# GpSimd makes the selection matrices of a graph kernel's max pooling, in place of VectorE

## The chip, the cores and the metric

The kernel runs on one core of one Trainium2 chip. The metric is the device time of one execution in microseconds (us), with all eight graphs computed in it. A core has five engines with instruction queues of their own: TensorE (PE in the profile; its weight loads are PEld), VectorE (DVE), ScalarE (ACT), GpSimd (POOL) and SyncE (SP), which here issues the transfers. Each works strictly in the order of its queue, and they meet through semaphores.

## The reference

Eight graphs of 1024 nodes with 128 features and a 0/1 adjacency matrix pass through four residual layers:

```python
h = relu(layernorm(x)); x = x + attention(h, adj)      # 4 heads, masked softmax, Wo, layernorm
h = relu(layernorm(x)); x = x + gated_gnn(h, adj)      # 3 rounds: A^T (h W_i), GRU cell
h = relu(layernorm(x)); x = x + max_pool_gnn(h, adj)   # max over the first 25 neighbours of each node
h = relu(layernorm(x)); x = x + two_convs(h, adj)      # mean over neighbours, elu
```

The change touches the third layer. For every node it takes the elementwise maximum of the features of its first 25 neighbours, in order of index:

```python
vals, idx = jax.lax.top_k(jnp.where(mask, -jnp.arange(N), -inf), 25)
feats = jnp.where((vals > -inf)[..., None], h[idx], -inf)
agg = feats.max(axis=2)           # max with 0 where a node has at most 25 neighbours
```

## The kernel before

**Turns.** Work on three graphs overlaps. Stages named `a_` do attention and the gated layer of one graph, `b_` the pooling and the convolutions of the graph before it, `c_` the first normalisation of the graph after it. A turn does one of each. There are ten turns: one with `c` alone, one with `a` and `c`, six in a loop with all three, one with `a` and `b`, one with `b` alone. So seven turns have both `a` and `b`. All engines meet at a barrier between turns.

**The order** within a turn is written out by hand in `order_of`, as one list of stages. Every engine walks through this one list and issues its own part of each stage, so a stage that waits on an engine holds what stands behind it there, of whichever graph.

**Pooling by slots.** The neighbours of a node are numbered within each tile of 128 source nodes. `b_rank` stores in `edgeT` a number for each edge: 2k+1 for the k-th neighbour within the tile. Slot i (0 to 47) stands for tile i // 6 and neighbour number i % 6. Its selection matrix `onehot` is 128 x 1024, f16, and holds 1 where `edgeT` equals that number. TensorE multiplies the features (their high and their low f16 part) by it into two half banks of the PSUM tile `G`, four matmuls in all, and VectorE takes the maximum with `uT` for each half. The few nodes with more than six neighbours in a tile are done later in `b_extra`, which makes its own matrices on VectorE.

**Buffers.** `onehot` has two buffers, and `G` is a ring of three half banks. On VectorE the stage `b_slot` i first makes the matrix of slot i+1, which needs that TensorE has finished slot i-1, and then takes the two maxima of slot i:

```python
def b_slot(i):
    if i + 1 < TILES * FIXED:
        if i:
            wait_filled(dve, f"slot{i - 1}_{HALVES - 1}")
        set_onehot(i + 1)
```

**Where the slots stand.** Slot 0 comes before the attention. Slots 1 to 36 are spread over the 35 attention steps; one step is the scores of one head for 128 nodes (line 708), masking with the row's minimum on VectorE (line 1012), the exponential on ScalarE (line 513), and eight transposes with their copies (lines 721 and 524). Slots 37 to 47 stand between the end of the attention and the gated layer:

```python
order += [("a_rinv",), ("a_edge", 0), ("b_slot", 37), ("a_edge", 1), ("a_edge", 2), ("a_edge", 3),
          ("b_slot", 38), ("a_y",), ("a_edge", 4), ("a_stats", 0), ("a_edge", 5), ("a_edge", 6), ("a_edge", 7),
          ("a_maxdeg",), ("b_slot", 39), ("b_slot", 40), ("a_ynorm",), ("b_slot", 41), ("b_slot", 42),
          ("a_gain",), ("a_stats", 1), ("b_slot", 43), ("b_slot", 44), ("a_affine", 0), ("b_slot", 45),
```

Here `a_stats` 0 and `a_ynorm` normalise the attention's output, `a_gain` adds it to x, `a_stats` 1 and `a_affine` make the normalised input of the gated layer.

**GpSimd before the change** does little: the inverse standard deviations (`rstd_of`, lines 444 and 447), one addition for each graph (`a_beta`, line 454), and two reductions over partitions, `partition_all_reduce`, in `b_counts` (line 471: how many slots each tile needs) and in `a_maxdeg` (line 466: the largest degree).

Of the kernel before, what the change touches and what calls it, by code (L numbers as in the profile page):

```python
# [21 lines left out]
TILES = NODES // P  # L22
# [3 lines left out]
HALVES = NODES // HALF  # L26
# [7 lines left out]
FIXED = 6  # L34
# [89 lines left out]
def program(nc, A, out):  # L124
# [3 lines left out]
    ALU = mybir.AluOpType  # L128
# [4 lines left out]
    with ctx:  # L133
        def sb(name, shape, dt):
            return ctx.enter_context(nc.sbuf_tensor(name, shape, dt))

        def sem(name):
            s = ctx.enter_context(nc.semaphore(name))
            sems.append(s)
            return s  # L140
# [26 lines left out]
        slotnum = sb("slotnum", [P, SLOTS + 1], f32)  # L167
# [51 lines left out]
        edgeT = sb("edgeT", [P, TILES, NODES], f16)  # L219
        onehot = sb("onehot", [P, 2, NODES], f16)  # L220
# [57 lines left out]
        onehot_ready = sem("onehot_ready")  # L278
# [79 lines left out]
        def stages(block, following, ahead, graph):  # L358
# [7 lines left out]
            def halves(j):  # L366

                return slice(j * HALF, (j + 1) * HALF), slice(j * PER_HALF, (j + 1) * PER_HALF)
# [4 lines left out]
            def place_of(name):  # L373

                w, i = TURN[name]
                bank = i % RINGS[w]
                return BANKS[w][:, bank, :], i // RINGS[w], filled[w][bank], drained[w][bank]

            def wait_filled(eng, name):
                bank, before, full, _ = place_of(name)  # L380
                eng.wait_ge(full, before + 1)
                return bank

            def wait_drained(eng, *names):
                for name in names:
                    _, before, _, empty = place_of(name)
                    eng.wait_ge(empty, before + 1)

            def is_drained(ins, name):
                ins.then_inc(place_of(name)[3], 1)  # L390
# [48 lines left out]
            @block.gpsimd  # L439
            def _(pool):  # L440
                def rstd_of(w, n):

                    pool.wait_ge(meanvar_ready[w], TILES * (n + 1))
                    nc.gpsimd.tensor_scalar(rstd[w][:, :], meanvar[w][:, :, 1], EPS, None,
                                            op0=ALU.add).then_inc(var_ready[w], 1)
                    pool.wait_ge(var_ready[w], n + 1)
                    nc.gpsimd.tensor_tensor(rstd[w][:, :], rstd[w][:, :], minus_half[:, :],
                                            op=ALU.pow).then_inc(rstd_ready[w], 1)

                for stage in ORDER:  # L450
                    if stage == ("a_beta",):

                        pool.wait_ge(x_loaded, 16)
                        nc.gpsimd.tensor_tensor(ax[:, :, :], ax[:, :, :],
                                                rows[:, BETA:BETA + 1, :].to_broadcast([P, TILES, DIM]),
                                                op=ALU.add).then_inc(beta_added, 1)
                    elif stage[0] == "b_stats":
                        rstd_of(1, stage[1])
                    elif stage[0] == "a_stats":
                        rstd_of(0, stage[1])  # L460
                    elif stage[0] == "c_stats":
                        rstd_of(2, 0)
                    elif stage == ("a_maxdeg",):

                        pool.wait_ge(edge_ready, TILES + 1)
                        nc.gpsimd.partition_all_reduce(maxdeg_all[:, :], maxdeg[:, :], P,
                                                       bass.bass_isa.ReduceOp.max).then_inc(maxdeg_ready, 1)
                    elif stage == ("b_counts",):

                        wait_drained(pool, "counts")  # L470
                        nc.gpsimd.partition_all_reduce(slots_all[:, :], slots_f[:, :], P,
                                                       bass.bass_isa.ReduceOp.max).then_inc(slots_known, 1)
# [172 lines left out]
            def _(pe):  # L645
                def fill(name):
                    bank, before, _, empty = place_of(name)
                    if before:
                        pe.wait_ge(empty, before)
                    return bank  # L650
# [311 lines left out]
            def _(dve):  # L962
                small = [0]

                def link(ins):

                    small[0] += 1
                    ins.then_inc(dve_small, 1)
                    dve.wait_ge(dve_small, small[0])
# [190 lines left out]
                def b_first():  # L1160

                    link(nc.vector.memset(uT[:, :], 0.0))
                    set_onehot(0)

                def set_onehot(i):

                    if i % FIXED == 0:
                        wait_drained(dve, *(f"rank_{i // FIXED}_{j}" for j in range(HALVES)))
                    nc.vector.tensor_scalar(onehot[:, i % 2, :], edgeT[:, i // FIXED, :],  # L1169
                                            slotnum[:, i % FIXED:i % FIXED + 1], None,  # L1170
                                            op0=ALU.is_equal).then_inc(onehot_ready, 1)

                def b_slot(i):
                    if i + 1 < TILES * FIXED:
                        if i:
                            wait_filled(dve, f"slot{i - 1}_{HALVES - 1}")
                        set_onehot(i + 1)
                    for j in range(HALVES):
                        half, name = halves(j)[0], f"slot{i}_{j}"
                        if i:  # L1180
                            wait_drained(dve, f"slot{i - 1}_{j}")
                        is_drained(nc.vector.tensor_tensor(uT[:, half], uT[:, half], wait_filled(dve, name),  # L1182
                                                           op=ALU.max), name)
# [63 lines left out]
                for stage in ORDER:  # L1247
# [41 lines left out]
                    elif name == "a_limit":  # L1289
                        a_limit()  # L1290
                    elif name == "b_stats":
                        mean_and_var(1, args[0], x)
                    elif name == "b_affine":
                        b_affine(*args)
                    elif name == "b_counts":
                        b_counts()
                    elif name == "b_table":
                        b_table()
                    elif name == "b_first":
                        b_first()  # L1300
                    elif name == "b_slot":
                        b_slot(*args)
                    elif name == "b_extra":
                        b_extra()
                    elif name == "b_pool":
                        b_pool()
                    elif name == "b_degree":
                        b_degree()
                    elif name == "b_cgather":
                        b_cgather(*args)  # L1310
                    elif name == "b_conv":
                        b_conv(*args)
                    elif name == "b_cnatural":
                        if args[0] < CONVS - 1:
                            low_of(low, high, args[1], f"cnat{args[0]}_{args[1]}", high_ready, 5 + HALVES * args[0])
                        else:
                            add_to(h, x, args[1], f"cnat{args[0]}_{args[1]}")
# [50 lines left out]
```

## Time and profile before

| | us |
|---|---|
| median of 3 runs | 2352.84 |
| lowest and highest run | 2351.51, 2366.0 |
| span of the profiled execution | 2359.0 |

The page gives no other time of the profiled execution than its span from first to last instruction, which lies 6.2 us (0.3%) over the median and within the runs shown.

| engine | busy us | share of the span | instructions |
|---|---|---|---|
| TensorE, matmuls | 1817.5 | 77% | 13430 |
| VectorE | 1612.1 | 68% | 3328 |
| ScalarE | 1363.1 | 58% | 2353 |
| GpSimd | 111.7 | 5% | 147 |

The selection matrices are 384 VectorE instructions (48 for each of 8 graphs) of 486 ns in the mean, 186.6 us of busy time in all. The shares are means over stages in which different engines are the limit. The duration of an instruction includes what it overlaps with its neighbours, so from the timeline one reads how far apart two instructions start, and in brackets how long the engine stood idle before one and who released it.

### The profile page before, as it was taken

To read this page: it belongs to the slowest core of one execution; us is meant where nothing else is said; L and a number is where in the kernel's file an instruction comes from. 1 tells how busy PE (TensorE), PEld (TensorE's weight loads), DVE (VectorE), ACT (ScalarE), POOL (GpSimd) and SP (SyncE) were. 2 spreads that over 40 slices of the span, in tenths; PEclk is the share of its full clock that TensorE was granted. 3 is DMA by queue.
4 is the path that set the end of the run, shared out by engine and by line. 5 is a ranking of instruction groups with operands and counts; after the bars stand their busy time and mean duration, and the time that the engine had idled before them with its cause. 6 is when DMAs were issued, how large, how long until landed. Compare 5 with 4: busy or idle time off the path is not lost. (4 is left out here: it accounts for less than half of the span.)

```text
span 2359.0 us, 37432 instructions
## 1 busy us (share of the span) xinstructions
PE 1817.5 (77%) x13430; PEld 992.8 (42%) x13430; DVE 1612.1 (68%) x3328; ACT 1363.1 (58%) x2353; POOL 111.7 (5%) x147
## 2 busy tenths in 40 slices
PE   3747798867967679796895968969597878969665
PEld 2533454434533345344551444534353444534212
DVE  3534599556974569865895648966598558966683
ACT  3964686447853478545892458835685458934301
POOL 1000000000000000000000000010000000000000
PEclk7979799888987889898996979989798989989897
DMA  3100310012100121002100031000310012000000
GB/s 107 46 10 1 90 39 8 10 55 55 37 10 1 54 55 37 8 3 80 48 19 10 1 87 41 19 10 1 101 45 1 10 57 62 27 1 1 27 1 10
DMA packets 47513, 75.72 MB, mean 32 GB/s; under 512 B 3904, under 2 KB 29760, under 8 KB 46272
## 3 DMA queue, kind: packets, MB, share of 16 engines
q1 hardware_dynamic: 47296, 72.90, 10.6%
q8 instruction: 128, 2.10, 0.4%
q14 instruction: 89, 0.73, 0.1%
HBM read 43.52 MB, written 4.19 MB: 20 GB/s over the span
## 5 line engine op out<-in xcount | busy, mean ns | idle before, releaser
L1182 DVE TENSOR_TENSOR uT<-uT,G 128x512 f32<-128x512 f32 x768 | 494.4, 687 | 31.2 <-PE G L840 31.1
L839 PE MATMUL G<-onehot,high 128*128 128x512 f16 x776 | 325.2, 419 | 191.1 <-DVE onehot L1169 124.7
L1012 DVE CUSTOM_DVE_ANT_0 masked<-AB,edge 128x1024 f32<-128x1024 f32 x256 | 313.1, 1223 | 97.7 <-PE AB L708 97.7
L513 ACT ACTIVATE prob<-masked,negmax 128x1024 f32<-128x1024 f32 x256 | 293.0, 1145 | 99.8 <-DVE negmax L1012 99.1
L840 PE MATMUL G<-onehot,low 128*128 128x512 f16 x776 | 321.5, 414 | 0.0
L721 PE MATMUL AB<-ident,prob 128*128 128x128 f32 x2048 | 283.0, 283 | 36.1 <-ACT probT L524 33.8
L721 PEld LDWEIGHTS AB<-ident,prob 128*128 128x128 f32 x2048 | 235.9, 145 | 121.5 <-ACT prob L513 66.6
L524 ACT ACTIVATE probT<-AB 128x512 f32<-128x512 f32 x512 | 274.8, 585 | 8.2 <-PE AB L721 8.0
L839 PEld LDWEIGHTS G<-onehot,high 128*128 128x128 f16 x776 | 77.2, 99 | 425.3 <-DVE onehot L1169 203.7
L1169 DVE TENSOR_SCALAR onehot<-edgeT,slotnum 128x1024 f16<-128x1024 f16 x384 | 186.6, 486 | 1.3 <-DVE attU L1034 0.2
L671 PE MATMUL AB<-edge,ahigh 128*128 128x512 f16 x384 | 156.3, 407 | 36.0 <-DVE alow L1108 24.6
L708 PE MATMUL AB<-stack 128*128 128x512 f16 x512 | 155.8, 386 | 9.6 <-DMA stack<-probT 8.6
L671 PE MATMUL AB<-edge,alow 128*128 128x512 f16 x384 | 155.7, 405 | 0.0
L571 ACT ACTIVATE stack<-AB,half_b 128x512 f32<-128x512 f32 x144 | 96.6, 686 | 88.0 <-PE AB L798 88.0
L736 PE MATMUL O<-probT,v 128*32 128x128 f32 x4096 | 140.2, 278 | 0.8 <-ACT probT L524 0.8
L481 ACT ACTIVATE h<-x,shift_b,rstd_b 128x128 f32<-128x128 f32 x128 | 52.5, 480 | 143.1 <-DVE shift_b L982 143.1
L736 PEld LDWEIGHTS O<-probT,v 128*32 128x32 f32 x4096 | 106.0, 111 | 41.2 <-issue 40.9
L798 PE MATMUL AB<-attU,wgate 128*128 128x512 f16 x432 | 112.2, 385 | 3.8 <-ACT edgeT L585 3.2
L798 PE MATMUL AB<-ahT,whh 128*128 128x512 f16 x432 | 112.3, 388 | 0.0
L671 PE MATMUL G<-edge,high 128*128 128x512 fp8e4 x256 | 98.7, 385 | 10.4 <-DVE low L1071 9.8
L840 PEld LDWEIGHTS G<-onehot,low 128*128 128x128 f16 x776 | 80.9, 104 | 42.5 <-issue 7.3
L671 PE MATMUL G<-edge,low 128*128 128x512 fp8e4 x256 | 98.6, 385 | 0.0
(161 smaller groups left out, 2591.7 us busy)
## 6 DMA issues: line engine op xcount, KB each, us to landing
raw<-in_adj_dram SPq DMA_DIRECT2D x64, 512.0 KB, 3.5
stack<-probT SPq DMA_DIRECT2D x128, 128.0 KB, 2.4
edge<-ahead SPq DMA_DIRECT2D x8, 1024.0 KB, 6.6
ah<-in_x_dram SPq DMA_DIRECT2D x8, 512.0 KB, 4.2
ax<-in_x_dram SPq DMA_DIRECT2D x8, 512.0 KB, 8.3
out_dram<-h SPq DMA_DIRECT2D x8, 512.0 KB, 3.2
rows<-in_rows_dram SPq DMA_DIRECT2D x1, 320.0 KB, 3.8
wih<-in_wihT_dram SPq DMA_DIRECT2D x1, 192.0 KB, 2.5
```

The source lines that it names most:

```text
L513: nc.scalar.activation(prob[:, s % 2, :], masked[:, s % 2, :], ACT.Exp, scale=-1.0, bias=negmax[:, s:s + 1], accum_out=rowsum[:, s:s + 1])\
L524: nc.scalar.activation(probT[:, (s - 1) % RING, j * PER_HALF:(j + 1) * PER_HALF, :], in_tiles(PT[:, j, :]), ACT.Copy).then_inc(probT_ready ...
L671: last = nc.tensor.matmul(bank, part[:, t, :], mask[:, t, halves(j)[0]], start=(t == 0 and i == 0), stop=(t == TILES - 1 and i == 1))
L708: last = nc.tensor.matmul(S[:, halves(j)[0]], qs[:, hd, t * P:(t + 1) * P], ks[:, hd, halves(j)[0]], start=True, stop=True)
L721: last = nc.tensor.transpose(PT[:, j, t * P:(t + 1) * P], prob[:, s % 2, m * P:(m + 1) * P], ident[:, :])
L736: last = nc.tensor.matmul(O[HEAD * hd:HEAD * (hd + 1), 0:P], v[:, m, HEAD * hd:HEAD * (hd + 1)], probT[:, (t * HEADS + hd) % RING, m, :], ...
L798: last = nc.tensor.matmul(bank, w, src, start=(k == 0), stop=(k == len(passes) - 1))
L839: nc.tensor.matmul(bank, high[:, t, :], hot[:, half], start=True, stop=False)
L840: return nc.tensor.matmul(bank, low[:, t, :], hot[:, half], start=False, stop=True)
L1012: nc.vector.tensor_tensor_reduce(out=masked[:, s % 2, :], in0=S[:, :], in1=barred[:, s // HEADS, :], scale=-1.0, scalar=3.0e38, op0=ALU.ad ...
L1169: nc.vector.tensor_scalar(onehot[:, i % 2, :], edgeT[:, i // FIXED, :], slotnum[:, i % FIXED:i % FIXED + 1], None, op0=ALU.is_equal).then_ ...
L1182: is_drained(nc.vector.tensor_tensor(uT[:, half], uT[:, half], wait_filled(dve, name), op=ALU.max), name)
```

## The change

`set_onehot` moves from the VectorE program to the GpSimd program, where it is called at the same stages of the list: matrix 0 at `b_first`, matrix i+1 at `b_slot` i. The operation, its data, the two buffers and the counting of `onehot_ready`, on which TensorE waits, stay as they are.

```diff
                 for stage in ORDER:
-                    if stage == ("a_beta",):
+                    if stage[0] == "b_first":
+                        set_onehot(0)
+                    elif stage[0] == "b_slot" and stage[1] + 1 < TILES * FIXED:
+                        set_onehot(stage[1] + 1)
+                    elif stage == ("a_beta",):
...
+                def set_onehot(i):
+
+                    if i >= 2:
+                        wait_filled(pool, f"slot{i - 2}_{HALVES - 1}")
+                    if i % FIXED == 0:
+                        wait_drained(pool, *(f"rank_{i // FIXED}_{j}" for j in range(HALVES)))
+                    nc.gpsimd.tensor_scalar(onehot[:, i % 2, :], edgeT[:, i // FIXED, :],
+                                            slotnum[:, i % FIXED:i % FIXED + 1], None,
+                                            op0=ALU.is_equal).then_inc(onehot_ready, 1)
...
                 def b_slot(i):
-                    if i + 1 < TILES * FIXED:
-                        if i:
-                            wait_filled(dve, f"slot{i - 1}_{HALVES - 1}")
-                        set_onehot(i + 1)
                     for j in range(HALVES):
```

GpSimd's queue around `a_maxdeg`, in a turn with attention and pooling, before the change. A row is line, operation, output<-inputs, size, and the semaphores waited for; `ISA` without operands is an instruction on GpSimd itself that computes nothing of the kernel:

```order
L444 TENSOR_SCALAR rstd_a<-meanvar_a 128x8 [waits meanvar_ready_a]
L447 TENSOR_TENSOR rstd_a<-rstd_a,minus_half 128x8 [waits var_ready_a]
L466 ISA
L466 ISA maxdeg_all<-maxdeg 128x1 [waits edge_ready]
L444 ISA
L444 TENSOR_SCALAR rstd_a<-meanvar_a 128x8 [waits meanvar_ready_a]
L447 TENSOR_TENSOR rstd_a<-rstd_a,minus_half 128x8 [waits var_ready_a]
```

The same place with the change:

```order
L456 TENSOR_SCALAR onehot<-edgeT,slotnum 128x1024 [waits filled_b1]
L444 TENSOR_SCALAR rstd_a<-meanvar_a 128x8 [waits meanvar_ready_a]
L447 TENSOR_TENSOR rstd_a<-rstd_a,minus_half 128x8 [waits var_ready_a]
L480 ISA
L480 ISA maxdeg_all<-maxdeg 128x1 [waits edge_ready]
L456 ISA
L456 TENSOR_SCALAR onehot<-edgeT,slotnum 128x1024 [waits filled_b0]
L456 TENSOR_SCALAR onehot<-edgeT,slotnum 128x1024 [waits filled_b2]
L456 TENSOR_SCALAR onehot<-edgeT,slotnum 128x1024 [waits drained_b0,drained_b2,filled_b1]
L456 TENSOR_SCALAR onehot<-edgeT,slotnum 128x1024 [waits filled_b0]
L444 TENSOR_SCALAR rstd_a<-meanvar_a 128x8 [waits meanvar_ready_a]
L447 TENSOR_TENSOR rstd_a<-rstd_a,minus_half 128x8 [waits var_ready_a]
```

The matrices of slots 40 to 43 now stand behind the reduction and its two `ISA` rows and ahead of the second normalisation's `rstd_a`.

VectorE's queue behind `maxdeg`, with the change (slots 39 and 40, then `a_ynorm`, then slot 41):

```order
L1136 TENSOR_REDUCE maxdeg<-outdeg 128x1 [waits edge_ready]
L1183 TENSOR_TENSOR uT<-uT,G 128x512 [waits filled_b1,drained_b2]
L1183 TENSOR_TENSOR uT<-uT,G 128x512 [waits filled_b2,drained_b0]
L1183 TENSOR_TENSOR uT<-uT,G 128x512 [waits filled_b0,drained_b1]
L1183 TENSOR_TENSOR uT<-uT,G 128x512 [waits filled_b1,drained_b2]
L996 SCALAR_TENSOR_TENSOR shift_a<-meanvar_a,rstd_a 128x8 [waits rstd_ready_a]
L1183 TENSOR_TENSOR uT<-uT,G 128x512 [waits filled_b2,drained_b0]
```

One `onehot` row ahead of each pair of `uT` rows has left this queue; the maxima of slot 40 still stand ahead of `shift_a`.

## Rows read from the trace of the kernel before

**Rows 1.** Windows, whole core: start:end, length, busy time of each engine, TensorE clock granted

```profile
586.00:646.00 60.00, 58.41 (x600) 34.98 (x599) 58.91 (x110) 53.81 (x91) 0.00 (x0) 1.00 0.11 37
676.00:706.00 30.00, 16.49 (x53) 6.11 (x54) 22.28 (x61) 9.87 (x22) 5.23 (x5) 0.72 0.07 18
```

**Rows 2.** Timeline, VectorE, steady attention (steps 7 to 32): start us, us, engine, line

```profile
580.69 1.23 DVE L1012 CUSTOM_DVE_ANT_0 masked<-AB,edge 128x1024 f32<-128x1024 f32 x1 [2.44 <-PE AB L708]
...
602.89 0.49 DVE L1169 TENSOR_SCALAR onehot<-edgeT,slotnum 128x1024 f16<-128x1024 f16 x1
603.28 1.28 DVE L1182 TENSOR_TENSOR uT<-uT,G 128x512 f32<-128x512 f32 x2
...
656.33 1.22 DVE L1012 CUSTOM_DVE_ANT_0 masked<-AB,edge 128x1024 f32<-128x1024 f32 x1 [0.51 <-PE AB L708]
```

**Rows 3.** Timeline, VectorE, attention of the turn without pooling

```profile
111.23 1.23 DVE L1012 CUSTOM_DVE_ANT_0 masked<-AB,edge 128x1024 f32<-128x1024 f32 x1 [1.97 <-PE AB L708]
...
122.32 1.22 DVE L1012 CUSTOM_DVE_ANT_0 masked<-AB,edge 128x1024 f32<-128x1024 f32 x1 [1.97 <-PE AB L708]
```

**Rows 4.** Timeline, GpSimd, around `a_maxdeg` of the same turn

```profile
677.53 1.70 POOL L447 TENSOR_TENSOR rstd_a<-rstd_a,minus_half 128x8 f32<-128x8 f32 x1
685.05 1.14 POOL L466 PARTITION_ALL_REDUCE maxdeg_all<-maxdeg  x1 [5.82 <-issue]
693.01 0.26 POOL L444 TENSOR_SCALAR rstd_a<-meanvar_a 128x8 f32<-128x8 f32 x1 [6.83 <-issue]
```

**Rows 5.** Timeline, VectorE and one TensorE row, from the first statistics to the gated layer

```profile
680.04 0.16 DVE L982 SCALAR_TENSOR_TENSOR shift_a<-meanvar_a,rstd_a 128x8 f32<-128x8 f32 x1
...
683.46 1.23 DVE L1042 TENSOR_TENSOR ah<-ah,rows 128x1024 f32<-128x1024 f32 x1
...
687.54 0.62 DVE L977 BATCH_NORM_AGGREGATE meanvar_a<-stats_a 128x2 f32<-128x6 f32 x8
...
688.59 0.61 PE L839 MATMUL G<-onehot,high 128*128 128x512 f16 x1 [5.14 <-DVE onehot L1169]
...
689.42 0.63 PE L839 MATMUL G<-onehot,high 128*128 128x512 f16 x1
...
695.08 0.17 DVE L982 SCALAR_TENSOR_TENSOR shift_a<-meanvar_a,rstd_a 128x8 f32<-128x8 f32 x1 [3.76 <-POOL rstd_a L447]
```

**Rows 6.** Groups of GpSimd instructions, shapes apart: count, busy us, mean ns

```profile
L454 POOL TENSOR_TENSOR ax<-ax,rows 128x1024 f32<-128x1024 f32 x8 | 19.1, 2393 | 61.8 <-issue 50.2 <-DMA ax<-in_x_dram 11.7
...
L444 POOL TENSOR_SCALAR rstd_b<-meanvar_b 128x8 f32<-128x8 f32 x16 | 3.9, 241 | 720.8 <-DVE meanvar_b L977 720.8
...
L309 POOL MEMSET ones_row<- 128x1024 f16 x1 | 1.0, 951 | 0.0
L311 POOL MEMSET slotnum<- 128x1 f32 x26 | 0.9, 98 | 0.0
```

**Rows 7.** Timeline, VectorE beside a long GpSimd instruction, two turns

```profile
539.89 2.34 POOL L454 TENSOR_TENSOR ax<-ax,rows 128x1024 f32<-128x1024 f32 x1 [7.61 <-issue]
540.10 2.68 DVE L1003 TENSOR_TENSOR probT<-rwide,probT 128x512 f16<-128x512 f32 x1 [0.55 <-ACT probT L505]
...
1111.44 1.28 DVE L989 TENSOR_TENSOR v<-AB,rows 128x512 f32<-128x512 f32 x2
1111.98 2.33 POOL L454 TENSOR_TENSOR ax<-ax,rows 128x1024 f32<-128x1024 f32 x1 [7.08 <-issue]
```

**Rows 8.** Timeline, the start of the turn with pooling alone

```profile
2202.11 0.39 POOL L471 PARTITION_ALL_REDUCE slots_all<-slots_f  x1 [5.79 <-issue]
...
2210.86 0.57 PE L839 MATMUL G<-onehot,high 128*128 128x512 f16 x1
```

**Rows 9.** Chain that ended last, same turn: first and last of 36 such pieces

```profile
2232.80 0.81 DVE uT L1182 x2
...
2288.45 0.88 DVE uT L1182 x2
```

**Rows 10.** Timeline, TensorE, end of attention: slot 38, ahead of `a_y`

```profile
670.36 0.61 PE L839 MATMUL G<-onehot,high 128*128 128x512 f16 x1 [0.25 <-DVE onehot L1169]
```

More of the change, by code:

```diff
@@ L1162, in b_first @@
                     link(nc.vector.memset(uT[:, :], 0.0))
[L1163 to L1171, printed above, removed]
                 def b_slot(i):
-                    if i + 1 < TILES * FIXED:
-                        if i:
-                            wait_filled(dve, f"slot{i - 1}_{HALVES - 1}")
-                        set_onehot(i + 1)
                     for j in range(HALVES):
```

## The prediction

> **What bounds the kernel now.** I read the windows first, to find which engine is the limit where the slots stand; then the timeline of each such stretch; then GpSimd's own rows, since the change makes a nearly idle engine part of the path. In steady attention VectorE is busy 58.9 of 60 us, TensorE 58.4, ScalarE 53.8 [rows 1]: VectorE is the limit, with two engines close behind. In the turn with pooling alone the chain that ended last is nothing but VectorE's maxima, a pair every 1.59 us [rows 9]. Between attention and the gated layer nobody is the limit: VectorE 22.3 of 30, TensorE 16.5 at a mean clock of 0.72 [rows 1]. There a chain is, in the order of the stage list: statistics, `rstd_a` on GpSimd, shift on VectorE, scaling on ScalarE, gain, statistics again. GpSimd's rows there hold the number that decides the forecast: before the reduction it stands 5.82 us in "issue", after it 6.83 us, before any other instruction runs [rows 4]. Neither is a wait for data. Today VectorE works through slots 39 to 44 meanwhile, and the second shift waits 3.76 us for it at the end [rows 5].
>
> **What one matrix costs on GpSimd.** The trace has no such instruction. The nearest rows: the same operation on 8 elements, 0.241 us; a memset of the same 1024 f16 elements, 0.951 us, against 0.098 for one element, so 0.83 ns an element; an addition of two tensors of 1024, 2.393 us [rows 6]. The new instruction reads one tensor and writes one. I take the fixed 0.24 and the memset's slope: 0.24 + 1016 x 0.00083 = 1.1 us. The ends are 0.95 (it cannot be quicker than a memset) and 2.39. The Trainium skill, "GPSIMD Engine Reference", § 3.1, warns of more: ordinary loops there take about 1.8 cycles an element at best, which at 1.2 GHz would make it some 1.5 us as an estimate, plus the dispatch; § 4.1 says that one-input operations run roughly at line rate, about 0.85 us. No run here shows either; the ends above hold both.
>
> **Steady attention.** Removed: one matrix per step. It occupies VectorE for 603.28 - 602.89 = 0.39 us, not its 0.49 of duration [rows 2]. From step 7 to step 32 it is 656.33 - 580.69 = 75.6 us [rows 2], 25 steps of 3.03 or 12.1 for four (in four there are one conversion of fresh adjacency and one copy of a sum); without matrices VectorE could do 12.1 - 1.56 = 10.5. But the turn without pooling, in which VectorE stands idle before each masking, still needs 122.32 - 111.23 = 11.09 us for four [rows 3]. That is the floor of the other engines, and TensorE has four slot matmuls in each step on top. I take 11.45, so 0.65 for four and 4 us for the 25 steps of a turn. The first seven wait on ScalarE's rank copies too; I give them nothing. Bounds: 0 and 6 x 1.56 = 9. GpSimd is no limit here: 1.1 in a step of about 2.9, and its buffer comes free a whole step ahead.
>
> **End of attention.** Slots 32 to 36 follow each other closely, each 0.39 shorter on VectorE; the last attention sums on TensorE stand among them: 1 us. Slot 38 holds TensorE's `a_y` back today, because it waits for its matrix from VectorE until 670.36 [rows 10]; with matrices made ahead it starts behind slot 37, 1 us earlier. Together 2 us a turn.
>
> **The reduction.** Times as in the trace, before those gains. GpSimd ends `rstd_a` at 679.23, the reduction at 686.19, and is free at 693.0 [rows 4]. Matrix 40 now stands behind that: ready at 694.1. TensorE, idle for so long, runs at half clock: after 5 us of idleness it went at 0.43 us a matmul, 0.83 for two [rows 5], so the slot takes 1.7; with a hand-off of 0.2 and 0.7 for the last maximum it is finished at 696.8. Behind it on VectorE is the first shift: 696.8 instead of 680.04, 16.8 late. From there to the gain 3.42 (ScalarE's scaling), as today, while slots 41 and 42 just keep up: 700.2. Gain and statistics take 688.1 - 683.46 = 4.6: 704.9. GpSimd's `rstd_a` 2.3: 707.2, no gap ahead of it any more. But matrix 44 stands behind it, 1.1, its slot 1.7 on TensorE and 0.9 for hand-off and last maximum: 710.9. Only then comes the second shift, instead of at 695.08: **15.8 us late**. About 1 comes back, since slots 45 to 47 are no longer in TensorE's way before the transposes: 15 us a turn. Bounds: 13 (the matrix at 0.95 and TensorE warm) and 20 (at 2.39 each of matrices 40, 42 and 44 adds 1.3).
>
> The Trainium skill, "GPSIMD Engine Reference", § 2.1, puts the first call to a freshly loaded kernel at about 6 us, with no instruction shown; the trace has 5.82 and 6.83. By the page's figure the seven turns would lose some 6 us less; the sum stays with the rows.
>
> **Start of a turn.** The reduction of `b_counts` is followed by the same gap, but matrix 0 is needed only some 10 us later. The long addition stands at its end today and holds a VectorE operation with two SBUF inputs for 2.68 us instead of 0.69 [rows 7]. Now matrices 0 and 1 stand there, 2.2 us together, later or with a gap between: 0.5 us gained a turn. The addition moves behind matrix 4, where a matrix has a step of slack.
>
> **Pooling alone.** A slot takes (2288.45 - 2232.80) / 35 = 1.59 us [rows 9]. Without matrices VectorE needs 1.20; GpSimd 1.1; the loop through two buffers (1.1, plus 1.0 of TensorE and 0.2 of hand-off, for two slots) the same. 36 slots run in this pattern (the other twelve also wait on ranks or on the start): 36 x 0.39 = 14. Matrix 0 is ready at 2202.5 + 7.4 + 1.1 = 2211.0, where TensorE begins today at 2210.86 [rows 8]: nothing lost. I take 13.
>
> **Sum.** A turn: -4 -2 +15 -0.5 = +8.5; seven turns +59.5; pooling alone -13; together **+46 us** on a span of 2359.0, 2%. The median of the runs is 6.2 us below that span; on it the forecast is 2352.8 + 46 = **2399 us**.
>
> **The rivals.**
> - *GpSimd's gap is hidden (faster).* If the gap behind the reduction were not paid by matrix 40, say because the next instruction starts within 1 us, the stall would shrink by 6 and matrix 40 would come at 688; if both gaps went, the stall would be about 2. Then a turn is -4.5, seven -32, with -13: 2308 us. It decides where the stall is below 6.5 us a turn. Against it: the gap stands before the first instruction of another kind here, and the like one at the start of a turn (7.61 [rows 7]), and the queue with the change has the same empty row there. 5%.
> - *Attention gains its full share.* Four steps at 10.5 instead of 11.45 would give 9.4 a turn instead of 4: 2399 - 38 = 2361, within 1%. Against it the 11.09 of the turn without pooling. 12%.
> - *The matrix is slow.* At 1.65 us: 1.7 more in the stall, 1 more at the end of attention, and 36 x (1.65 - 1.20) = 16 in pooling alone: 2399 + 19 + 16 = 2434. At 2.39: 5 and 4 more a turn and 36 x 1.19 = 43: 2505. Nothing but the addition of two inputs speaks for the latter. 18% and 6%.
> - *Contention.* VectorE operations with two SBUF inputs are held by a running GpSimd instruction [rows 7]; the maxima and the masking read one operand from PSUM, like the addition to v, which took 1.28 us for two beside the same instruction and was not held [rows 7]. By the Trainium skill, "SBUF — State Buffer", on the shared port pair, VectorE's fast one-input modes are locked out as well, and the trace agrees with the rest. The eight conversions of fresh adjacency, the copies and the low parts could be held, some 14 a turn, half a matrix each at worst: 7 x 14 x 0.5 = 49, so up to 2448; at a third of that, 2415. 9% that it is over 20.
>
> **Chances.** The forecast's own case has 50%. About 1% is what a measurement of this kernel can tell from no change, so the borders are 2329 and 2376. Faster 5%: the first rival. Within 1% 14%: the second, and some of the forecast's low edge. Slower 81%. Low end 2364 by the second rival, high end 2440 by the slower matrix; 2 in 10 are left out for the hidden gap below, and the two-input speed and full contention above.
>
> **What the profile after would show.** GpSimd `onehot` near 1.1 us, x384. A gap of 6 to 7 us before matrix 40 in each of seven turns, and VectorE idle some 14 us before the second `uT` pair behind `maxdeg`; the distance from `rstd_a` at its start to the second shift 33.4 us instead of 17.6. Four attention steps at 11.45 instead of 12.1. Slots 1.2 us apart in the last turn. The forecast falls if that idle stretch is short, or if `onehot` takes over 1.6 us.

## The result, and the profile after

The change makes the kernel 8% slower: 2547.05 us in the median of 4 runs (2544.04 to 2549.22) against 2352.18 for the kernel before on the same chip, a ratio of 1.081 (95% interval 1.077 to 1.084). That is 195 us more. The forecast was 46 us more, with a range that ended at 2440: the direction was right, the size was a quarter of the measured one.

The page of the kernel after, its span, its busy times, and the two groups around the matrices (line, engine, operation, count | busy us, mean ns | idle before, released by):

```profile
span 2547.4 us, 37440 instructions
...
PE 1843.1 (72%) x13430; PEld 1017.6 (40%) x13430; DVE 1490.0 (58%) x2944; ACT 1361.4 (53%) x2353; POOL 1198.8 (47%) x531
...
L456 POOL TENSOR_SCALAR onehot<-edgeT,slotnum 128x1024 f16<-128x1024 f16 x384 | 1093.0, 2860 | 190.7 <-PE G L854 78.0
L1183 DVE TENSOR_TENSOR uT<-uT,G 128x512 f32<-128x512 f32 x768 | 498.7, 682 | 324.9 <-PE G L854 323.3
```

One matrix takes 2.86 us on GpSimd, against 1.1 in the forecast and 0.49 on VectorE before. That is more than the 2.39 of the addition of two tensors [rows 6], which the forecast had taken as the upper end. VectorE lost 122 us of work and now waits 323 us for slots.

Windows of the kernel after (start:end, length, busy time of PE, PEld, DVE, ACT and POOL, granted clock): steady attention, the stretch behind it, and the turn with pooling alone:

```profile
602.53:672.45 69.92, 68.00 (x721) 43.71 (x720) 63.01 (x107) 64.31 (x108) 67.70 (x25) 1.00 0.10 32
694.00:734.00 40.00, 10.09 (x22) 2.46 (x23) 12.80 (x37) 3.86 (x10) 21.98 (x12) 0.54 0.00 0
2362.00:2475.00 113.00, 75.08 (x160) 17.16 (x160) 55.05 (x80) 0.00 (x0) 113.00 (x41) 0.50 0.00 0
```

GpSimd is busy all 113 of 113 us in the last stretch: there it is the only limit. TensorE's granted clock is 0.50 there, the lower of its two levels, where the kernel before had 1.00, the upper one, among its slots of the same turn:

```profile
2225.00:2290.00 65.00, 49.23 (x165) 9.29 (x163) 65.00 (x123) 0.00 (x0) 0.00 (x0) 1.00 0.00 1
```

Since GpSimd never stands idle in the later stretch, the lower clock costs nothing in it.

The stretch behind attention in the second of the seven turns, the turn of [rows 4] and [rows 5]: GpSimd, then VectorE:

```profile
694.62 1.69 POOL L447 TENSOR_TENSOR rstd_a<-rstd_a,minus_half 128x8 f32<-128x8 f32 x1
702.20 0.38 POOL L480 PARTITION_ALL_REDUCE maxdeg_all<-maxdeg  x1 [5.88 <-issue]
709.63 11.32 POOL L456 TENSOR_SCALAR onehot<-edgeT,slotnum 128x1024 f16<-128x1024 f16 x4 [7.05 <-issue]
725.57 0.25 POOL L444 TENSOR_SCALAR rstd_a<-meanvar_a 128x8 f32<-128x8 f32 x1 [4.62 <-DVE meanvar_a L991]
```

```profile
694.12 0.13 DVE L1136 TENSOR_REDUCE maxdeg<-outdeg 128x1 f32<-128x8 f32 x1
694.16 1.27 DVE L1183 TENSOR_TENSOR uT<-uT,G 128x512 f32<-128x512 f32 x2
713.68 0.69 DVE L1183 TENSOR_TENSOR uT<-uT,G 128x512 f32<-128x512 f32 x1 [18.24 <-PE G L854]
...
715.14 0.16 DVE L996 SCALAR_TENSOR_TENSOR shift_a<-meanvar_a,rstd_a 128x8 f32<-128x8 f32 x1
...
731.67 0.69 DVE L1183 TENSOR_TENSOR uT<-uT,G 128x512 f32<-128x512 f32 x1 [5.02 <-PE G L854]
...
733.13 0.16 DVE L996 SCALAR_TENSOR_TENSOR shift_a<-meanvar_a,rstd_a 128x8 f32<-128x8 f32 x1
```

The two gaps of GpSimd are as before, 5.88 and 7.05 us, but matrices 40 to 43 now stand behind them, and VectorE stands idle 18.24 us for slot 40 with the first shift queued behind it. A second wait of 5.02 us is for slot 44, whose matrix stands behind the second `rstd_a`. In the kernel before `maxdeg` of this turn started at 676.82, and the second shift at 695.08 [rows 5]:

```profile
676.82 0.12 DVE L1122 TENSOR_REDUCE maxdeg<-outdeg 128x1 f32<-128x8 f32 x1
```

Steady attention, first and last masking of the same 24 steps (VectorE):

```profile
602.53 1.23 DVE L1026 CUSTOM_DVE_ANT_0 masked<-AB,edge 128x1024 f32<-128x1024 f32 x1 [0.90 <-PE AB L722]
...
672.45 1.23 DVE L1026 CUSTOM_DVE_ANT_0 masked<-AB,edge 128x1024 f32<-128x1024 f32 x1 [0.90 <-PE AB L722]
```

24 steps take 69.9 us, 11.65 for four. Before they took 72.3, from the first masking of [rows 2] at 580.69 to this one:

```profile
653.00 1.22 DVE L1012 CUSTOM_DVE_ANT_0 masked<-AB,edge 128x1024 f32<-128x1024 f32 x1 [0.23 <-PE AB L708]
```

VectorE now waits 0.90 us for TensorE's scores in every fourth step, while TensorE is busy 68.0 of the 69.9 us at a clock of 1.00. And the turn with pooling alone (GpSimd's row merges 41 matrices; VectorE's two rows are one slot apart):

```profile
2359.38 115.63 POOL L456 TENSOR_SCALAR onehot<-edgeT,slotnum 128x1024 f16<-128x1024 f16 x41
```

```profile
2369.05 0.69 DVE L1183 TENSOR_TENSOR uT<-uT,G 128x512 f32<-128x512 f32 x1 [1.28 <-PE G L854]
...
2371.87 0.69 DVE L1183 TENSOR_TENSOR uT<-uT,G 128x512 f32<-128x512 f32 x1 [1.28 <-PE G L854]
```

A slot takes 115.63 / 41 = 2.82 us in place of 1.59 [rows 9].

**A ledger.** From the starts of the same instructions in both traces (first masking of a turn to that of the next, six differences) a turn with attention and pooling is 17.7 us longer. Of that the 24 steady steps are -2.4, the last masking to `maxdeg` +1.3 (21.7 in place of 20.4), `maxdeg` to the second shift +21.1 (39.5 in place of 18.4), all else -2.3. The turn with pooling alone is 59 us longer. 7 x 17.7 + 59 = 183, of the 188 between the spans; most of the rest is that the seventh turn, which the six differences leave out, is 22 us longer.

### The profile page after: what moved, and what is told of

It is laid out like the page before. It is cut to its first block and busy times, and to the rows that moved or that the text cites. A ratio compares the mean times of both kernels' runs of the same rounds, so it can differ in the third digit from the quotient of the medians.

```text
span 2547.4 us, 37440 instructions
## 1 busy us (share of the span) xinstructions
PE 1843.1 (72%) x13430; PEld 1017.6 (40%) x13430; DVE 1490.0 (58%) x2944; ACT 1361.4 (53%) x2353; POOL 1198.8 (47%) x531
## 5 line engine op out<-in xcount | busy, mean ns | idle before, releaser
L456 POOL TENSOR_SCALAR onehot<-edgeT,slotnum 128x1024 f16<-128x1024 f16 x384 | 1093.0, 2860 | 190.7 <-PE G L854 78.0
L853 PE MATMUL G<-onehot,high 128*128 128x512 f16 x776 | 347.6, 448 | 366.0 <-POOL onehot L456 297.2
L854 PE MATMUL G<-onehot,low 128*128 128x512 f16 x776 | 348.4, 449 | 0.0
L853 PEld LDWEIGHTS G<-onehot,high 128*128 128x128 f16 x776 | 82.6, 106 | 571.5 <-POOL onehot L456 388.0
L495 ACT ACTIVATE ah<-ah,shift_a,rstd_a 128x128 f32<-128x128 f32 x64 | 25.5, 480 | 212.8 <-DVE shift_a L996 212.8
```

The costliest lines, as they stand in the source:

```text
L456: nc.gpsimd.tensor_scalar(onehot[:, i % 2, :], edgeT[:, i // FIXED, :], slotnum[:, i % FIXED:i % FIXED + 1], None, op0=ALU.is_equal).then_ ...
L853: nc.tensor.matmul(bank, high[:, t, :], hot[:, half], start=True, stop=False)
L854: return nc.tensor.matmul(bank, low[:, t, :], hot[:, half], start=False, stop=True)
```

## Experiments

Each ratio is to the kernel before, run on the same chip in the same session, where its median was 2352 to 2361 us. In the diffs, `on_pool(i)` says whether GpSimd makes matrix i; what it doesn't make, VectorE makes at its old place. These kernels count the matrices of the two buffers in two semaphores, since two engines may now fill them; the first two experiments below keep the one semaphore.

### The price of the instruction by itself

```diff
+                for _ in range(2):
+                    step(g.tensor_scalar(o, e, n, None, op0=ALU.is_equal))
+                    step(g.tensor_scalar(o, e, 3.0, None, op0=ALU.is_equal))
+                    step(g.tensor_scalar(o, e, n, None, op0=ALU.mult))
...
+                    step(g.tensor_tensor(hT[:, :], uT[:, :], uT[:, :], op=ALU.add))
+                    step(g.tensor_copy(o, e))
```

> The kernel before with an extra stretch at the start in which GpSimd runs single instructions one after the other on 128 x 1024 data (the selection matrix's own form; with a constant in place of the column of slot numbers; mult, max and add in place of the comparison; f32 in place of f16; half and quarter length; one-byte input; copy; additions of two tensors), then three stretches in which GpSimd repeats one form while VectorE runs three of its own. The output is the reference's. In the trace of the change one matrix takes 2.84 us. Theory 1 (the price is that of the comparison or of the column operand): add and mult, or the form with a constant, take near 1.1 us, and only is_equal or the column is at 2.84. Theory 2 (every tensor_scalar on GpSimd costs this much an element): all forms of 1024 elements lie between 2.4 and 2.9 us, half length at 1.5, quarter at 0.9, f32 as f16. Theory 3 (the f16 type costs it): f32 near 1.1 to 1.4. For the stretches beside VectorE: if a running GpSimd instruction holds VectorE's two-input and fast one-input instructions for its whole length, they take up to 2.8 us in all three; if it depends on GpSimd's form, they take under 1.4 beside the matrix form and over 2 beside the addition of two tensors.

GpSimd's groups in the stretch of single instructions (two of each; line 378 is the matrix's own form, 379 has a constant for the column of slot numbers, 380 multiplies, 384 is f32, 386 and 387 are half and quarter length, 392 has a one-byte input):

```profile
L392 POOL TENSOR_SCALAR onehot<-edge,slotnum 128x1024 f16<-128x1024 uint8 x2 | 5.7, 2854 | 0.2
L380 POOL TENSOR_SCALAR onehot<-edgeT,slotnum 128x1024 f16<-128x1024 f16 x2 | 5.7, 2851 | 0.2
L378 POOL TENSOR_SCALAR onehot<-edgeT,slotnum 128x1024 f16<-128x1024 f16 x2 | 5.7, 2849 | 0.2
...
L384 POOL TENSOR_SCALAR hT<-uT,slotnum 128x1024 f32<-128x1024 f32 x2 | 5.7, 2846 | 0.2
...
L379 POOL TENSOR_SCALAR onehot<-edgeT 128x1024 f16<-128x1024 f16 x2 | 5.5, 2766 | 0.2
...
L390 POOL TENSOR_TENSOR hT<-uT 128x1024 f32<-128x1024 f32 x2 | 3.8, 1892 | 0.2
L386 POOL TENSOR_SCALAR onehot<-edgeT,slotnum 128x512 f16<-128x512 f16 x2 | 3.1, 1565 | 0.2
L391 POOL COPY onehot<-edgeT 128x1024 f16<-128x1024 f16 x2 | 2.1, 1036 | 0.1
L387 POOL TENSOR_SCALAR onehot<-edgeT,slotnum 128x256 f16<-128x256 f16 x2 | 1.8, 920 | 0.2
```

Theories 1 and 3 fall, theory 2 holds. A `tensor_scalar` on GpSimd takes 2.77 to 2.85 us for 1024 elements, whatever the operation, the type and the scalar; (2849 - 920) / 768 = 2.5 ns an element and 0.28 us fixed. A copy takes 1.04 us, and an addition of two tensors 1.89 (both inputs were the same tensor here): the form with one tensor and a scalar is dearer than the form with two. No `tensor_scalar` makes the matrix cheaper. A comparison of two tensors, with the slot's number repeated in the second, was not tried.

In the same kernel VectorE ran three of its own instructions beside GpSimd; the shortest that each took in these stretches is 0.69, 0.68 and 0.41 us. First rows beside `tensor_scalar`, then rows beside the addition of two tensors:

```profile
94.69 0.69 DVE L414 TENSOR_TENSOR attU<-uT 128x512 f32<-128x512 f32 x1 [78.61 <-PEq L395]
95.29 0.69 DVE L415 COPY degrec<-uT 128x1024 f32<-128x1024 f32 x1
95.90 1.26 DVE L416 TENSOR_SCALAR edgeT<-edgeT 128x1024 f16<-128x1024 f16 x1
...
129.66 2.38 DVE L415 COPY degrec<-uT 128x1024 f32<-128x1024 f32 x1
131.96 2.11 DVE L416 TENSOR_SCALAR edgeT<-edgeT 128x1024 f16<-128x1024 f16 x1
134.21 2.16 DVE L414 TENSOR_TENSOR attU<-uT 128x512 f32<-128x512 f32 x1
```

The addition of two tensors holds VectorE for 1.5 to 1.7 us, every time. `tensor_scalar`, though longer, holds it 0.6 to 0.85 us where it does, and five of the nine instructions not at all. Of the two expectations the second came true: it depends on GpSimd's form.

### The sum at the assumed price

GpSimd makes 320 of the 1024 columns.

```diff
-                    nc.gpsimd.tensor_scalar(onehot[:, i % 2, :], edgeT[:, i // FIXED, :],
+                    nc.gpsimd.tensor_scalar(onehot[:, i % 2, 0:320], edgeT[:, i // FIXED, 0:320],
```

> The changed kernel in which GpSimd makes only the first 320 of the 1024 columns of each matrix (the rest keeps what is there, so the pooling is not the reference's; all other work is as in the changed kernel). From the measured 0.92 us for 256 columns and 1.56 for 512 one matrix should then take 1.1 us, the price that the prediction assumed. Theory 1 (the price of the matrix is the mis-sized term, the sum around it was sound): 2399 us as predicted, give or take 12: the stall behind the reduction still there at 15 to 17 us a turn, attention quicker than before, slots of the last turn 1.2 apart. Rival (the sum itself was wrong as well, by contention or by a chain that it left out): over 2440, or under 2370.

Measured: 1.021 (1.018 to 1.024), which is +49 us on the 2352 of the kernel before, where the forecast had +46. The median itself, 2412.7 us, lies 2 us over the expected 2399 give or take 12, on a chip where the kernel before took 2361.2. GpSimd's matrices took 1.10 us. The rows of `maxdeg` and slot 40 in the second of the seven turns, and its second shift (VectorE):

```profile
679.27 0.13 DVE L1137 TENSOR_REDUCE maxdeg<-outdeg 128x1 f32<-128x8 f32 x1
...
696.87 0.69 DVE L1184 TENSOR_TENSOR uT<-uT,G 128x512 f32<-128x512 f32 x1 [16.28 <-PE G L855]
...
712.32 0.16 DVE L997 SCALAR_TENSOR_TENSOR shift_a<-meanvar_a,rstd_a 128x8 f32<-128x8 f32 x1
```

`maxdeg` to the second shift takes 33.05 us here, 33.5 in the mean of the turns: 15.0 more than before. The rest of the sum is set beside the forecast in the section on why the prediction missed. Theory 1 holds: the total of the sum was near, and the price in it was not.

### The sum at no price

```diff
+                cut = slice(0, 8) if on_pool(i) else slice(0, NODES)
```

> The changed kernel with 8 of 1024 columns in each of GpSimd's 384 matrices (the pooling is not the reference's), 0.24 us each: what is left of the change if the matrices cost nothing. Theory 1 (attention is held at 11.65 us for four steps by TensorE's queue, since it stood there at a price of 2.84 and at 1.1; the gap behind the reduction costs 15 us a turn at any price; the turn with pooling alone gains 14 by VectorE's 1.20 a slot): attention 69.9 us again, the stretch before the first shift still 15 us longer, 1 to 2 us a turn less than with 1.1: 1.015 to 1.019 of the kernel before. Rival (attention was held by GpSimd's matrices in both): attention under 68 us.

Measured: 1.020 (1.017 to 1.023), 0.31 us a matrix; not distinguishable from the one with 1.1, and a little over what was expected. Attention again takes 69.9 us, and `maxdeg` to the second shift 31.6 us in the mean, 13.2 more than before. So below 1.1 us the price hardly matters: what is left is the order on GpSimd, two gaps ahead of matrix 40. The 69.9 us are the same at 0.3, 1.1 and 2.84 us a matrix, and every fourth step waits for the scores there too, so GpSimd's matrices don't set them. TensorE, busy 68.0 of 69.9 us, is the likely floor; no run made its work shorter.

### Without the reduction in the way

```diff
-                    elif stage == ("a_maxdeg",):
+                    elif stage == ("a_maxdeg",) and graph is None or stage == ("b_extra",) and ahead is not None:
```

> The changed kernel with GpSimd's reduction for the largest degree moved behind matrix 47 in the turns with attention and pooling, so that no gap stands ahead of matrix 40. Theory 1 (gap and price add up on one chain): matrix 40 comes 13.3 us earlier, each of seven turns is shorter by 13, 93 us in all: 2454 us. Rival (the price alone is the loss and the gap is covered): 2530 or more. Rival (the gap is all of it in these turns): 2400 or less.

Measured: 1.042 (1.040 to 1.044), 2454.5 us, where 2454 was expected. GpSimd behind attention:

```profile
680.24 1.69 POOL L459 TENSOR_TENSOR rstd_a<-rstd_a,minus_half 128x8 f32<-128x8 f32 x1
681.94 11.32 POOL L373 TENSOR_SCALAR onehot<-edgeT,slotnum 128x1024 f16<-128x1024 f16 x4
...
717.43 0.38 POOL L482 PARTITION_ALL_REDUCE maxdeg_all<-maxdeg  x1 [6.10 <-issue]
```

The matrices follow `rstd_a` at once, the gap stands behind them where nobody waits for it, and `maxdeg` to the first shift shrinks from 21.5 to 7.7 us (VectorE):

```profile
679.74 0.13 DVE L1138 TENSOR_REDUCE maxdeg<-outdeg 128x1 f32<-128x8 f32 x1
...
687.46 0.16 DVE L998 SCALAR_TENSOR_TENSOR shift_a<-meanvar_a,rstd_a 128x8 f32<-128x8 f32 x1
```

The gaps cost 93 us of the 195.

### The parts

```diff
+            def on_pool(i):
+                both = ahead is not None
+                return both and i <= 36          # attention and before
...
+                return both and i >= 37          # behind attention
...
+                return not both                  # the turn with pooling alone
```

> GpSimd makes matrices 0 to 36 in the seven turns with attention and pooling; VectorE makes 37 to 47 and all 48 of the turn with pooling alone. Theory 1 (a matrix of 2.84 us costs only where slots come faster than that, and the gap behind the reduction costs only because matrices stand behind it): attention keeps its gain of 2.4 us a turn, the start some 2, the last slots of attention lose about 2 to 3: together -2 to -4 a turn, 2325 to 2340 us. Rival (VectorE's own operations are held by GpSimd and that makes up a good part of the loss): 2360 or more. Rival (the loss is in attention, not behind it): over 2400.

> GpSimd makes only matrices 37 to 47 of the seven turns with attention and pooling, VectorE all others. Theory 1 (the loss of these turns arises behind attention, at the gap and at matrices 40 and 44): the two stretches between the shifts grow by 18 and 3 us as in the changed kernel, 19 to 20 us a turn: 2485 to 2495 us. Rival (part of the 21 is a late consequence of matrices made slowly during attention): under 2460.

> GpSimd makes the matrices only in the turn with pooling alone. Theory 1: slots there come 2.82 us apart instead of 1.59 (and 2.1 in the first ten), 56 to 59 us in all: 2408 to 2412 us; together with the other two parts this adds up to the changed kernel. Rival: the parts overlap and do not add up.

| GpSimd makes | median us | ratio (95% interval) | in us of 2352 |
|---|---|---|---|
| 0 to 36 in the seven turns | 2353.16 | 0.9985 (0.9973 to 0.9997) | -4 |
| 37 to 47 in the seven turns | 2495.29 | 1.056 (1.053 to 1.059) | +132 |
| 0 to 47 in the turn with pooling alone | 2415.89 | 1.023 (1.020 to 1.026) | +54 |
| all (the change) | 2547.05 | 1.081 (1.077 to 1.084) | +190 |

The parts add up to 182, the same as the 190 within their intervals: they hardly overlap. The whole loss of the seven turns arises behind attention. The first part came out less good than expected: steady attention has its -2.4 us a turn, but the stretch from the last masking to `maxdeg` takes 22.3 us in place of 20.4, and most of what attention gained is given back. The next run tests the reason: that slots 33 to 36 follow each other faster than GpSimd makes matrices.

### Handing over four slots earlier

```diff
+                return both and i <= 32
```

> GpSimd makes matrices 0 to 32 of the seven turns with attention and pooling, VectorE 33 to 47 and the turn with pooling alone. With matrices to 36 on GpSimd attention gained 2.4 us a turn and its end lost 1.6 to 1.8. Theory 1 (the end loses because slots 33 to 36 come faster than 2.84 us): that loss goes, 11 us in all: 2340 us, about 0.5% under the kernel before. Rival (the end loses because the other engines have less lead there, whoever makes the matrices): no change against the kernel before, 2350 to 2355.

Measured: 0.991 (0.989 to 0.994), 2340.4 us: faster than both kernels. Two maskings four steps apart (VectorE):

```profile
603.11 1.22 DVE L1028 CUSTOM_DVE_ANT_0 masked<-AB,edge 128x1024 f32<-128x1024 f32 x1 [0.90 <-PE AB L724]
...
614.76 1.23 DVE L1028 CUSTOM_DVE_ANT_0 masked<-AB,edge 128x1024 f32<-128x1024 f32 x1 [0.90 <-PE AB L724]
```

Four steps take 11.65 us, as with all matrices on GpSimd, and the end is back at 20.5 us in the mean of the turns. Theory 1 holds.

### Every second matrix

```diff
+                return both and 2 <= i <= 36 and i % 2 == 0
```

> GpSimd makes only the even matrices 2 to 36 in the seven turns with attention and pooling, VectorE all others. Theory 1: GpSimd has two steps, 6 us, for each 2.84 us matrix and is never the limit; VectorE is relieved of 0.39 us in every second step, so four steps take 11.3 (near the 11.09 of the turn without pooling) instead of 12.05: -4 to -5 a turn, 2317 to 2324 us, the fastest so far. Rival (contention eats the relief): 2345 to 2352, no change.

Measured: 1.011 (1.009 to 1.013), 2381.6 us. Both the theory and the rival missed: it is slower than before. GpSimd's row and VectorE's over four steps:

```profile
615.29 2.84 POOL L373 TENSOR_SCALAR onehot<-edgeT,slotnum 128x1024 f16<-128x1024 f16 x1 [4.34 <-PE G L856]
```

```profile
614.36 1.23 DVE L1028 CUSTOM_DVE_ANT_0 masked<-AB,edge 128x1024 f32<-128x1024 f32 x1 [0.54 <-PE AB L724]
...
615.72 0.96 DVE L373 TENSOR_SCALAR onehot<-edgeT,slotnum 128x1024 f16<-128x1024 f16 x1
...
621.27 0.75 DVE L373 TENSOR_SCALAR onehot<-edgeT,slotnum 128x1024 f16<-128x1024 f16 x1
...
626.90 1.23 DVE L1028 CUSTOM_DVE_ANT_0 masked<-AB,edge 128x1024 f32<-128x1024 f32 x1 [0.54 <-PE AB L724]
```

GpSimd's matrix starts just ahead of VectorE's, which then takes 0.96 and 0.75 us in place of 0.48. Four steps take 12.54 us. To tell holding from a bad rhythm, GpSimd's part was cut to 8 columns:

> As the kernel in which GpSimd makes only the even matrices 2 to 36, but GpSimd writes only 8 of the 1024 columns of each (the pooling is not the reference's), so that its instruction takes 0.24 us in place of 2.84 and cannot run beside VectorE's work for long. With whole matrices four attention steps took 12.54 us, against 12.05 in the kernel before, and VectorE's own matrices took 0.75 to 0.96 us in place of 0.48. Theory 1 (GpSimd's long instruction holds VectorE's matrices and conversions, and that costs more than the relief): four steps near 11.7 us and a ratio of 0.990 to 0.995 to the kernel before. Rival (making every second matrix elsewhere puts the steps out of balance, whatever GpSimd does): four steps stay at 12.3 to 12.6 and the ratio at 1.01.

```profile
599.24 1.22 DVE L1030 CUSTOM_DVE_ANT_0 masked<-AB,edge 128x1024 f32<-128x1024 f32 x1
...
600.38 0.48 DVE L375 TENSOR_SCALAR onehot<-edgeT,slotnum 128x1024 f16<-128x1024 f16 x1
...
611.29 1.22 DVE L1030 CUSTOM_DVE_ANT_0 masked<-AB,edge 128x1024 f32<-128x1024 f32 x1
```

Measured: 1.001 (0.999 to 1.003). Each of the two was half right. Without the long instruction beside it VectorE's matrix is back at 0.48 us and the loss is gone (24 steps 72.3 us, with it 75.2). TensorE waited for no matrix of GpSimd in these steps of either kernel, so the holding, and not a late matrix, costs all of that loss. But there is no gain either: four steps take 12.05 us as before, so relief in every second step alone buys nothing. Why they don't come down to 11.65 is open.

## Why the prediction missed

- **The price of a matrix, 1.1 us, is the step that failed.** It took the fixed part of a small `tensor_scalar` and the slope of a memset; the slope is 2.5 ns an element, not 0.83, and a matrix took 2.86 us in the changed kernel. The range of the price failed too: its upper end, 2.39, was the addition of two tensors, on the assumption that two inputs cost more than one; by themselves they take 1.89 and 2.85. The same kernel at 1.1 us is 1.021 of the kernel before, at the real price 1.081: of the 144 us between 46 and 190, the price, with what the longer instruction holds, accounts for 141. The prediction's own sign of being wrong, `onehot` over 1.6 us, is what the trace shows. Its sentence that its ends hold both estimates from the Trainium skill is wrong too: 0.85 lies below 0.95.
- **The reduction.** Forecast: 15.8 us late. Measured at 1.1 us: 15.0; at the real price 21.1, just over the bound of 20. The mechanism was right in place and in size: idle for slot 40, then the wait for slot 44 behind `rstd_a`.
- **Steady attention.** Forecast -4 us a turn, measured -2.4: four steps at 11.65, not 11.45. The 11.45 stood too near the 11.09 us of the turn without pooling, where TensorE has no slot matmuls between its scores. It was the same at every price tried.
- **End of attention.** Forecast -2. Measured -1.2 at 1.1 us, and +1.3 at the real price.
- **Start of a turn and time given back.** Forecast -0.5 and -1. Measured -2.3 together at 1.1 us and at the real price; the two were not separated.
- **Pooling alone.** Forecast -13. Measured at 1.1 us: -15; at the real price +59, since 2.82 us a slot takes the place of 1.59.
- **A turn and the total.** 8.5 us forecast, 9.1 measured at 1.1 us, 17.7 at the real price. That 8.5 and 9.1 lie so close is in part luck: attention and its end gave 2.4 us less than forecast, the start of the turn and the time given back 0.8 more, the reduction cost 0.8 less, and the turn with pooling alone gave 2 more.
- **The rivals.** The slow matrix was named with 24%, and at its upper end gave 2505; the true price lay beyond it. The hidden gap did not occur: both gaps stand in the trace. Attention's full share did not come: four steps take 11.65 us, not 10.5. Contention is real, but small in the change itself, where no VectorE matrix is left to be held: conversions of fresh adjacency take 1.00 us in place of 0.69 in steady attention, and at 1.1 us a matrix, where they take 0.69, the 24 steps need the same 69.9 us. The Trainium skill, "GPSIMD Engine Reference", § 4.1, has one-input operations at roughly line rate and two-input ones slower; the trace shows the copy near that, 1.04 us, but `tensor_scalar` at 2.85 and the addition at 1.89. The measurement decides. Two bounds were also loosely set: the low end, 2364, is given to the second rival, whose sum gives 2361, and the upper bound of the reduction, 20, would by its own 1.3 for each of three matrices be 18.9. Neither bears on the miss.

## What to carry to other kernels

An operation that the trace doesn't show should be run alone before a sum rests on it: here its price alone moved the time by 141 us. Work given to an idle engine inherits that engine's queue; before the change the reduction, with gaps of 6 and 7 us on both sides, had only `rstd_a` behind it, for which VectorE waited 3.76 us [rows 5]; with matrices behind it as well, the gaps cost 93 us. What helped was to give the engine only the stretch in which its slower instruction fits into the step, and to take the work back before the pace rises.

## What the runs showed of the hardware

- GpSimd's `tensor_scalar` costs 2.5 ns an element and its addition of a tensor to itself 1.89 us for 1024, less than the form with a scalar; the addition of a row repeated over tiles takes 2.39 us in the mean [rows 6]. Whether the second tensor or the repeated row makes that difference was not tested, and why `tensor_scalar` is the dearest is open.
- How far GpSimd holds VectorE goes by GpSimd's form. The Trainium skill, "SBUF — State Buffer", on the shared port pair, has an exclusive lock for the whole instruction. Beside the addition of two tensors the trace agrees: VectorE's 0.69 us copy took 2.38 each time. Beside `tensor_scalar` it doesn't: with an instruction of 2.85 us under way, VectorE's copies took 0.68 to 1.26 us. Where in the instruction the hold falls was not measured.
